# A gated convolution block on eight cores: a new schedule with the conv per pair of rows and the output projection in plain fp32

## What was changed

The program is written anew around steps of one front. The conv runs per pair (256 columns), the taps of pair m and its conv run two steps behind the front, the output projection three steps behind. zb has two buffers and alternates by pair. x stays in nine slots of two rows; the residual is added in place there, and the second load of x is gone. The output projection is two plain fp32 matmuls a row on z0 and s1, without hi and lo parts; Silu of the taps writes s1 in the order by phase. The core of the diff:

```diff
-X_SLOTS, RES_SLOTS, Y1_PAIRS, BLOCK_SLOTS, Z1_SLOTS, SIG_SLOTS = 3, 2, 3, 5, 5, 2
-FILLED = 6
-FIRST_OUT = 9
-FAST = 3
+X_SLOTS, Y1_SLOTS, BLOCK_SLOTS, SIG_SLOTS = 9, 4, 3, 3
...
-    STEPS = PAIRS + 3
...
+    STEPS = FRONTS + 3
...
+    def conv_bank(n):
+        return (p_blk, p_a[0], p_a[1], p_b)[n - LAST_CONV if n > LAST_CONV else 0][:, 0:TB]
+    TWO_OUT = ROWS * (PAIRS - 2)
     def out_bank(n):
-        return [p_o, p_b, p_a[0]][(n - ROTATE) % 3 if n > ROTATE else 0]
...
+        return p_norm if n > TWO_OUT and n % 2 else p_o
...
+        xr = sb("xr", [128, X_ROWS, T])
+        xsq = sb("xsq", [128, 2, PT])
...
+        rinv_b = sb("rinv_b", [128, 2, PT])
...
-        zb = sb("zb", [128, G, 2, TB])
+        zb = sb("zb", [128, 2, G, TB])
         z0 = sb("z0", [128, 2, ROWS * PH, TB])
-        z0_hi = sb("z0_hi", [128, 2, ROWS * PH, TB], f32r)
-        z0_lo = sb("z0_lo", [128, 2, ROWS * PH, TB], f32r)
-        z1 = sb("z1", [128, Z1_SLOTS, ROWS, T])
-        z1_hi = sb("z1_hi", [128, 2, ROWS, PH, TB], f32r)
-        z1_lo = sb("z1_lo", [128, 2, ROWS, PH, TB], f32r)
-        res = sb("res", [128, RES_SLOTS, ROWS, T])
...
+        z1 = sb("z1", [128, 2, ROWS, T])
+        s1 = sb("s1", [128, 2, ROWS, PH, TB])
+        def front(m):
+            at = x_slot(ROWS * m)
+            return xr[:, at + 1 - len(halves_of(m)):at + 1, :].rearrange("p r t -> p (r t)")
...
             def load(m):
                 if not valid(m, FRONTS):
                     return
                 if m >= X_SLOTS:
-                    sp.wait_ge(xn_ready, m - X_SLOTS + 1)
-                lo, hi = max(0, (ROWS * m - 1) * T), (ROWS * m + 1) * T
-                sp.dma_start(xr[:, m % X_SLOTS, PT - (hi - lo):PT], x_v[:, lo:hi]
-                             ).then_inc(x_loaded[m % X_SLOTS], 16)
+                    sp.wait_ge(stored[(m - X_SLOTS) % 2], stores_done(m - X_SLOTS))
+                if m >= X_SLOTS + 1:
+                    sp.wait_ge(stored[(m - X_SLOTS - 1) % 2], stores_done(m - X_SLOTS - 1))
+                lo, hi = max(0, ROWS * m - 1), ROWS * m + 1
+                at = x_slot(lo)
...
+            def move_z(m):
+                if not valid(m, PAIRS):
+                    return
+                sp.wait_ge(zb_ready, G * (m + 1))
+                if m >= 2:
+                    sp.wait_ge(p_o_ready, ROWS * (m - 1))
                 for q in range(ROWS * PH):
...
+                    sp.dma_start(z0[:, m % 2, q, :], zb[q * Q:(q + 1) * Q, m % 2, :, :]).then_inc(z_moved, 16)
...
-            def load_residual(m):
-                if not valid(m, PAIRS):
-                    return
-                place, loaded, _ = residual(m)
-                if residual_place(m) is not None:
-                    sp.wait_ge(xn_ready, FRONTS)
-                elif m < RES_SLOTS:
-                    sp.wait_ge(wout_ready, 1)
-                    sp.wait_ge(built, 8)
-                else:
-                    sp.wait_ge(stored[m % RES_SLOTS], 16 * (m // RES_SLOTS))
...
             def store(m):
                 if not valid(m, PAIRS):
                     return
-                sp.wait_ge(o_ready, ROWS * (m + 1))
-                sp.dma_start(out[:, ROWS * m:ROWS * (m + 1), :], residual(m)[0]).then_inc(stored[m % RES_SLOTS], 16)
-            def store_row(m, r):
-                sp.wait_ge(o_ready, ROWS * m + r + 1)
-                sp.dma_start(out[:, ROWS * m + r, :], residual(m)[0][:, r, :]).then_inc(last_stored, 16)
+                for r, at, n in store_runs(m):
+                    sp.wait_ge(o_ready, ROWS * m + r + n)
+                    sp.dma_start(out[:, ROWS * m + r:ROWS * m + r + n, :], xr[:, at:at + n, :]
...
+            for s in range(1, STEPS):
+                if s + 2 >= FAST:
+                    gather_ms(s + 2)
+                store(s - 4)
+                load(s + 4)
+                move_y(s, 0)
+                if s + 2 >= FAST:
+                    send_rinv(s + 2)
+                move_y(s, 1)
+                if s + 2 >= FAST:
+                    spread_rinv(s + 2)
+                move_z(s - 2)
+            for m in (PAIRS - 2, PAIRS - 1):
+                sp.wait_ge(stored[m % 2], stores_done(m))
...
-            def z1_low(m):
-                if not valid(m, PAIRS):
-                    return
-                pool.wait_ge(z1_hi_ready, m + 1)
-                high, low = z1_parts(m)
-                nc.gpsimd.tensor_tensor(low, z1_by_phase(m), high.bitcast(fp32), ALU.subtract
-                                        ).then_inc(z1_lo_ready, 1)
-            def z0_low(m):
-                if not valid(m, PAIRS):
-                    return
-                pool.wait_ge(z0_hi_ready, m + 1)
-                nc.gpsimd.tensor_tensor(z0_lo[:, m % 2, :, :], z0_place(m // 2)[:, m % 2, :, :],
-                                        z0_hi[:, m % 2, :, :].bitcast(fp32), ALU.subtract).then_inc(z0_lo_ready, 1)
...
+            for s in range(3, STEPS):
+                normalise(s + 1)
+                inverse_rms(s + 2)
+                xn_low(s + 1)
+                block_low(s)
...
-            def silu_block(quad, g):
-                if not valid(quad, PAIRS // 2):
-                    return
-                n = G * quad + g
+            def silu_block(m, g):
+                if not valid(m, PAIRS):
+                    return
+                n = G * m + g
                 act.wait_ge(blk_ready, n + 1)
-                if quad >= 1:
-                    act.wait_ge(z_moved, Z_MOVES * quad)
-                nc.scalar.activation(zb[:, g, :, :], conv_bank(n), ACT.Silu, bias=bblk[:, g:g + 1]
+                if m >= 2:
+                    act.wait_ge(z_moved, Z_MOVES * (m - 1))
+                else:
+                    act.wait_ge(blocks_ready, 2)
+                nc.scalar.activation(zb[:, m % 2, g, :], conv_bank(n), ACT.Silu, bias=bblk[:, g:g + 1]
                                      ).then_inc(zb_ready, 1)
...
             def silu_taps(m):
                 if not valid(m, PAIRS):
                     return
                 act.wait_ge(tap_done, len(TAPS) * (m + 1))
-                z = z1[:, m % Z1_SLOTS, :, :]
-                nc.scalar.activation(z, z, ACT.Silu, bias=bdw_sb[:, 1:2]).then_inc(z1_ready, 1)
-            def z1_high(m):
-                if not valid(m, PAIRS):
-                    return
-                act.wait_ge(z1_ready, m + 1)
-                if m in (E - 3, E - 2):
-                    act.wait_ge(a_ready, HB * (F + 1))
-                elif m >= 2:
-                    before = m - 4 if m == E - 1 else m - 2
-                    act.wait_ge(p_o_ready, ROWS * (before + 1))
-                nc.scalar.activation(z1_parts(m)[0], z1_by_phase(m), ACT.Copy
-                                     ).then_inc(z1_hi_ready, 1)
-            def z0_high(m):
-                if not valid(m, PAIRS):
-                    return
-                act.wait_ge(z_moved, Z_MOVES * (m // 2 + 1))
                 if m >= 2:
                     act.wait_ge(p_o_ready, ROWS * (m - 1))
-                nc.scalar.activation(z0_hi[:, m % 2, :, :], z0_place(m // 2)[:, m % 2, :, :], ACT.Copy).then_inc(z0_hi_ready, 1)
+                nc.scalar.activation(s1[:, m % 2, :, :, :], z1[:, m % 2, :, :].rearrange("p r (j t) -> p r t j", t=PH),
+                                     ACT.Silu, bias=bdw_sb[:, 1:2]).then_inc(z1_ready, 1)
...
+            for s in range(2, STEPS):
+                silu_taps(s - 3)
+                sigmoid(s, 0)
+                silu_block(s - 2, 0)
+                xn_high(s + 1)
+                sigmoid(s, 1)
+                silu_block(s - 2, 1)
+                sigmoid(s, 2)
+                silu_block(s - 2, 2)
+                square(s + 3)
+                sigmoid(s, 3)
+                block_high(s)
+                silu_block(s - 2, 3)
+                first_tap(s - 1)
...
             def add_residual(m, r):
                 if not valid(m, PAIRS):
                     return
-                dve.wait_ge(p_o_ready, ROWS * m + r + 1)
-                place, loaded, count = residual(m)
-                dve.wait_ge(loaded, count)
-                row = place[:, r, :]
-                nc.vector.scalar_tensor_tensor(out=row, in0=out_bank(ROWS * m + r)[:, :],
-                                               scalar=bout_sb[:, 0:1], in1=row, op0=ALU.add, op1=ALU.add
-                                               ).then_inc(o_ready, 1)
+                n = ROWS * m + r
+                dve.wait_ge(p_o_ready, n + 1)
+                row = xr[:, x_slot(n), :]
+                nc.vector.scalar_tensor_tensor(out=row, in0=out_bank(n)[:, :], scalar=bout_sb[:, 0:1], in1=row,
+                                               op0=ALU.add, op1=ALU.add).then_inc(o_ready, 1)
...
+            for s in range(2, STEPS + 1):
+                add_residual(s - 4, 1)
+                if s > 2:
+                    mean_squares(s + 2)
+                tap(s - 2, 0)
+                gate(s, 0)
+                tap(s - 2, 1)
```

(311 more changed lines are left out.)

269 lines of the change are left out of this document (59 added, 210 removed).

## The program it belongs to

```python
def _rmsnorm2d(x, g):
    ms = jnp.mean(jnp.square(x), axis=1, keepdims=True)
    return x * jax.lax.rsqrt(ms + EPS) * g[None, :, None, None]
B, C, F, T = x.shape            # 4, 128, 128, 512, fp32
H = w_dw.shape[0]               # 256
y = _rmsnorm2d(x, g_norm)
ab = jnp.einsum('oc,bcft->boft', w_in, y) + b_in[None, :, None, None]
a, b = (ab[:, :H], ab[:, H:])
y = a * jax.nn.sigmoid(b)
y = jax.lax.conv_general_dilated(y, w_dw, window_strides=(1, 1),
        padding=[((KH - 1) // 2, KH // 2), (KW - 1, 0)],      # KH = KW = 3, depthwise
        dimension_numbers=('NCHW', 'OIHW', 'NCHW'), feature_group_count=H) + b_dw[None, :, None, None]
y = jax.nn.silu(y)
out = jnp.einsum('co,boft->bcft', w_out, y) + b_out[None, :, None, None]
return x + out
```

## The kernel as it stood

| what | value |
|---|---|
| time, median of 3 runs (lowest to highest) | 592.18 us (587.9 to 595.43) |
| time of the profiled execution | 592.61 us |
| span of the profiled core (core 1, the slowest) | 590.7 us |
| spans of the eight cores | 581.3 to 590.7 us |
| granted TensorE clock of the cores | 0.911 to 0.965 |
| busy: TensorE, VectorE, ScalarE, GpSimd | 521.7, 502.7, 445.6, 432.0 us |
| TensorE idle ahead of conv matmuls, until Silu of zb on ScalarE | 23.9 us |
| input projection (p_a), first and last start | 20.9 and 544.2 us |
| output projection, first start | 121.8 us |
| HBM read, written | 51.28 MB, 16.91 MB |

### Profiler output for the unedited kernel

How to read it: one execution, slowest core, us unless ns; L and a number is a source line. 1 busy time by engine, 2 the same in 40 slices (tenths; PEclk the granted TensorE clock), 3 DMA queues, 4 the chain that set the end, 5 groups by cost and what they waited for, 6 DMA issues and landing times.

```text
span 590.7 us, 7627 instructions; the slowest of 8 cores (581.3 to 590.7 us)
## 1 busy us (share of the span) xinstructions
PE 521.7 (88%) x2340; PEld 400.1 (68%) x2340; DVE 502.7 (85%) x561; ACT 445.6 (75%) x566; POOL 432.0 (73%) x201
## 2 busy tenths in 40 slices
PE   2475699699999999999999899998999899897995
PEld 0343466477877888777777677776767687675773
DVE  4567999897998889898989979898989999797754
ACT  3476789696969888888979699896979696884641
POOL 3326776796979869696979787897979789763830
PEclk9997899888888888888999989998999999997998
DMA  4446545859686877868686759879796968545854
GB/s 118 120 123 122 134 119 121 182 131 213 176 219 166 201 210 164 222 169 207 181 211 204 180 178 199 225 148 210 185 232 150 227 143 191 166 95 156 242 153 173
DMA packets 65722, 102.90 MB, mean 174 GB/s; under 512 B 15380, under 2 KB 48788, under 8 KB 65684
## 3 DMA queue, kind: packets, MB, share of 16 engines
q1 hardware_dynamic: 65684, 102.43, 69.5%
HBM read 51.28 MB, written 16.91 MB: 115 GB/s over the span
## 4 chain that ended last, share of the span: by engine, by line
PE 43%; DMA 16%; DVE 10%; issue 10%; SPq 9%; POOL 8%; ACT 4%; ACTq 0%; DVEq 0%; POOLq 0%
PE p_blk L857 14%; DMA z<-zb 9%; PE p_b L803 8%; PE p_o L886 7%; PE p_a L803 7%; DVE p_tap L704 6%; SPq L278 5%; PE p_blk L861 4%; DMA ms_sb<-ms_row 3%; DVE y L688 2%; SPq L267 2%; DMA yb<-y 2%; POOL rinv L368 2%; POOL yb_lo L391 2%; POOL xn_lo L383 2%
## 5 line engine op out<-in xcount | busy, mean ns | idle before, releaser
L704 DVE SCALAR_TENSOR_TENSOR p_tap<-y,wdw,p_tap 128x1024 f32<-128x1024 f32 (+1 forms) x202 | 247.4, 1229 | 2.4
L688 DVE SCALAR_TENSOR_TENSOR y<-p_a,bin_sb,sig 128x512 f32<-128x512 f32 x130 | 96.9, 746 | 50.5 <-issue 29.3
L475 ACT ACTIVATE sig<-p_b,bin_half 128x512 f32<-128x512 f32 x117 | 79.7, 682 | 35.4 <-PE p_b L803 34.1
L391 POOL TENSOR_TENSOR yb_lo<-yb,yb_hi 128x1024 fp32r<-128x1024 f32 x33 | 72.5, 2196 | 44.8 <-ACT yb_hi L486 44.8
L857 PE MATMUL p_blk<-yb_hi,block_lo 128*128 128x512 f32 x198 | 83.8, 423 | 24.1 <-ACT zb L496 23.9
L368 POOL TENSOR_TENSOR rinv<-ms_sb,neg_half 128x8 f32<-128x8 f32 x33 | 64.8, 1963 | 47.6 <-DMA ms_sb<-ms_row 47.6
L478 ACT ACTIVATE sig<-sig,half 128x512 f32<-128x512 f32 x130 | 94.2, 724 | 4.3
L376 POOL TENSOR_TENSOR xn<-xr,rinv_b 128x1024 f32<-128x1024 f32 x30 | 73.3, 2442 | 20.1 <-DMA rinv_b<-rinv_dram 19.9
L400 POOL TENSOR_TENSOR z_lo<-z,z_hi 128x1024 fp32r<-128x1024 f32 x30 | 73.1, 2437 | 18.3 <-ACT z_hi L528 18.3
L857 PE MATMUL p_blk<-yb_lo,block_hi 128*128 128x512 f32 x198 | 82.9, 419 | 0.0
L857 PE MATMUL p_blk<-yb_hi,block_hi 128*128 128x512 f32 x198 | 82.5, 416 | 0.0
(11 more groups left out here) (125 smaller groups left out, 1093.0 us busy)
## 6 DMA issues: line engine op xcount, KB each, us to landing
xr<-x SPq DMA_DIRECT2D x35, 512.0 KB, 5.2
yb<-y SPq DMA_DIRECT2D x132, 128.0 KB, 4.2
rinv_b<-rinv_dram SPq DMA_DIRECT2D x32, 512.0 KB, 7.1
z<-zb SPq DMA_DIRECT2D x60, 256.0 KB, 4.7
res<-x SPq DMA_DIRECT2D x29, 512.0 KB, 8.8
out<-res SPq DMA_DIRECT2D x29, 512.0 KB, 5.4
y<-zb SPq DMA_DIRECT2D x4, 256.0 KB, 4.5
out<-xr SPq DMA_DIRECT2D x2, 512.0 KB, 2.7
```

Of the source, the lines that this page charges most:

```text
L391: nc.gpsimd.tensor_tensor(yb_lo[:, s, :, 1:1 + TB], yb[:, :, :], yb_hi[:, s, :, 1:1 + TB].bitcast(fp32), ALU.subtract).then_inc(yb_lo_read ...
L475: nc.scalar.activation(s, b_bank(n)[:, :], ACT.Tanh, bias=bin_half[:, HB + h:HB + h + 1], scale=0.5).then_inc(tanh_ready, 1)
L688: nc.vector.scalar_tensor_tensor(out=y, in0=a, scalar=bin_sb[:, h:h + 1], in1=s, op0=ALU.add, op1=ALU.mult).then_inc(y_ready, 1)
L704: last = nc.vector.scalar_tensor_tensor(out=after[:, r:r + n, :], in0=y1[:, at:at + n, kw:kw + T], scalar=wdw[:, kh * KW + kw:kh * KW + kw ...
```

## Forecast, written ahead of the run

The prediction took TensorE and VectorE both to bind in mid-run; 592 us plus 15 for longer steps, minus 30 at the end, some 3 less by shorter chains, gave 574 us, range 554 to 600.

## Timing with the edit

Change in run time: -4.8%.

The kernel after took 563.89 us (median of 4 runs, 561.62 to 564.75), the kernel before 592.36 us in the same comparison (587.9 to 595.43): a ratio of 0.952, 95% interval 0.945 to 0.959, or 28.5 us less. The spans of the two profiled cores are 590.7 and 562.0 us, 28.7 us apart, so the traces show the whole difference. Executions in which the cores of one die had a lower granted clock than those of the other and ran longer are left out of every median, range and ratio here.

What follows compares the result with a forecast made beforehand.

Steps and rivals of the forecast that it cites:

- the step grow from 15.8 to 16.3 us: Mid-run step of two rows: 0.5 us longer through more TensorE work and small gaps, adding 15 us over 29 steps.
- the 0.9 us of plain fp32: TensorE's output projection: four plain fp32 matmuls take 3.7 us a pair against 2.8 before, making 16.0 us of TensorE a step.
- the double zb: Second buffer of zb: removes part of TensorE's waiting; no size given.
- The 15.8 us: Step before, 350 to 500 us: 686 matmuls at about 72 a step make 9.5 steps of 15.8 us.
- The start: Start of the kernel, before the steady steps: stays about as it is, with no term in the sum.
- The end: After the last front: 51 us falls to about 20 with a lag of three steps, 30 us saved.
- The cost of plain fp32: Output projection on TensorE: 0.9 us per 512-column matmul, estimated from p_norm's 0.57 for 256, so 3.7 us a pair.
- The conv in matmuls of 256 columns: Conv per pair on TensorE: twice the matmuls at half the columns, two starting 0.24 us apart against 0.23, costing nothing.
- 3 us for shorter chains: Last term of the sum, place not given: shorter chains save some 3 us, giving 574 us.
- the strongest case for slower: Mid-run: fp32 passes and tighter engine waits make the step 17.3 us, adding 44 us, 606 us; chance of slower 0.17.

## Review

### Why the prediction came near, and which of its steps failed

The main cause of the 28.5 us is the step in mid-run, which fell from 16.46 to 15.50 us over 26 steps, 25 us. It fell mainly because the round trip through zb (Silu writes it, DMAs empty it, the next Silu waits for them) no longer holds ScalarE, and further because the splits into hi and lo went. In the kernel before, two buffers of zb alone (with the lo parts still computed but, to make room, not used in the output) gave 21.9 us (ratio 0.961, 0.948 to 0.975), the plain fp32 output projection without the splits alone 8.1 us (0.988), and both 37.0 us (0.940): 557.93 us in the old schedule, 6 us below the kernel after (0.952). So the rest of the rewrite was not needed for a gain of this size. The plain fp32 edit also gave z0, into which zb is emptied, a second buffer; its share was not measured apart. In the kernel after, where zb is emptied per pair and its data land in 2.7 us instead of 4.7, going back to one zb cost only 5.6 us.

The step that failed: the prediction had the step grow from 15.8 to 16.3 us, plus 15 us over 29 steps; it fell by 0.96 us instead. The prediction took the busy time of TensorE, 15.1 of 15.8 us, for what sets the step, added the 0.9 us of plain fp32 to it, and gave the double zb, said to remove "part of TensorE's waiting", no term in the sum. But two engines that are each 94 to 96% busy can both be waiting for a third thing: every second step waited for the DMA out of zb, and ScalarE's wait for it, up to 4.6 us at a quad, stood in the trace of the kernel before. Nor was the busy time all work: with both edits in the old schedule TensorE, plain fp32 included, fits in a step of 15.18 us. The 15.8 us, counted from matmul records at "about 72" a step, was too short as well: by VectorE's gates the nine steps from 352.1 to 497.3 us take 16.1 us each, and the 26 steps 16.46.

A lower granted clock, 0.91 in the 26 steps before and 1.00 in those after, had a small part. In the kernel before, cores with 0.97 and cores with 0.91 or 0.92 differ by some 0.15 us a step, about 4 of the 25 us, and with only the splits taken out the slowest core still had a step of 16.32 us at a clock of 0.98.

The start was to stay about as it is, and did not. It grew by 20 us: 6 us ahead of front 1, and 14 us in the five steps after it, where the conv now runs from the third step on and the output projection from the fourth. The end was forecast 30 us shorter and was 24 us shorter. Together start and end are worth about 4 us, not 30: work that left the end of the pipeline turned up at its start.

The cost of plain fp32 was sized about right: 3.7 us a pair was forecast from p_norm. In the timeline of TensorE in the kernel after (start us, us, engine, line, operation), a row's two products start 0.86 us apart and what follows starts 0.95 us after the second, so 3.6 us a pair, on one row:

```profile
350.88 1.02 PE L706 MATMUL p_o<-s,wout 128*128 128x512 f32 x2
351.74 1.02 PE L708 MATMUL p_o<-z,wout 128*128 128x512 f32 x2
352.69 0.64 PE L656 MATMUL p_norm<-xsq,ones 128*32 128x256 f32 x8
```

The Trainium skill, "FP8 and Floating Point Precision", section "TensorE Precision Notes", says that true fp32 takes four passes through the array; the trace agrees roughly, with 0.86 to 0.95 us against 0.23 us for one fp32r matmul of 512 columns, 3.7 to 4.1 times. The conv in matmuls of 256 columns cost next to nothing more, as forecast: they start 0.12 us apart, half of the 0.23 of one of 512.

So that 574 us lay 10 us from the measured 563.9 was luck, through errors that cancelled: the steps were put 40 us too long (plus 15 where minus 25 came), the start 20 us too short, the end 6 us too short, and 3 us for shorter chains were taken off that are not seen apart from the step; the strongest case for slower, a step of 17.3 us, did not come.

The step of the kernel after, 15.50 us, is not the shortest that was measured: the kernel before with both edits has 15.18. Both TensorE and VectorE are now full, busy 402.47 and 398.82 us of the 403; the chain of waits from 350 to 382 us stays on VectorE but for 0.1%, yet which of the two sets the step is not shown. VectorE's busy time in a step is 15.3 us in the one (398.82 / 26) and 14.9 in the other (386.24 / 26). The last section shows a likely reason for that difference; it was not tested by a run.

### What to carry to other kernels

A buffer that is written, moved by DMA and written again is a round trip, and on a queue that runs in order it holds everything behind it; look for the wait that comes back at the buffer's own period (here a short and a long step in turn, 14.4 and 18.5 us) before adding up busy times. A second limit can stand right behind the first, so try two fixes together as well as alone: here they gave 21.9 and 8.1 us alone, and 37.0 together. Try them in the old program as well: here they gave more there than the rewrite did. A shorter lag moves work from the end to the start; count both.

### What the runs showed of the hardware

VectorE's first tap, which reads y and z from SBUF, is stretched when GpSimd is already at work on a whole tile in SBUF. In the kernel after it takes 2.49 us on average for whole pairs, where the taps that read p_tap from PSUM take 1.28 us (VectorE's groups by form: busy us, mean ns):

```profile
L579 DVE SCALAR_TENSOR_TENSOR p_tap<-y,wdw,p_tap 128x1024 f32<-128x1024 f32 x184 | 236.0, 1283 | 2.4
...
L579 DVE SCALAR_TENSOR_TENSOR p_tap<-y,wdw,z 128x1024 f32<-128x1024 f32 x24 | 59.7, 2486 | 0.0
```

One such tap in the timelines of VectorE and of GpSimd (start us, us):

```profile
370.18 2.42 DVE L579 SCALAR_TENSOR_TENSOR p_tap<-y,wdw,z 128x1024 f32<-128x1024 f32 x1
...
373.17 2.60 DVE L579 SCALAR_TENSOR_TENSOR p_tap<-y,wdw,p_tap 128x1024 f32<-128x1024 f32 x2
```

```profile
369.10 2.41 POOL L329 TENSOR_TENSOR xn<-xr,rinv_b 128x1024 f32<-128x1024 f32 x1
372.40 1.68 POOL L321 TENSOR_TENSOR rinv<-ms_sb,neg_half 128x8 f32<-128x8 f32 x1 [0.89 <-DMA ms_sb<-ms_row]
374.05 2.40 POOL L336 TENSOR_TENSOR xn_lo<-xn,xn_hi 128x1024 fp32r<-128x1024 f32 x1
```

The tap begins 1.1 us into xn and ends at 372.60, 1.1 us after xn does (371.51), as if it had got nowhere until then. The two taps from PSUM at 373.17 take their usual 1.3 us each beside rinv and xn_lo. The Trainium skill, "GPSIMD Engine Reference", section "1. Specifications", says that GpSimd's way to SBUF is shared with VectorE and contended by VectorE instructions with two SBUF inputs; the trace agrees, with 2.42 against 1.28 us. In the kernel before with two zb and the plain fp32 output projection, where xn comes at another place in the step, the same tap takes 1.83 us on average. There one such tap came first, at 330.22 us: it took 1.28 us, and the xn that began 0.58 us into it took 2.96 us, where the one at 313.77 took 2.41.
